# Experts: the selecting matrix, the token weights' rows and the bias rows filled up from 24 to 128 rows

### Which function is being tuned?

```python
logits = x @ router_w + router_b
top_w, sel = jax.lax.top_k(logits, 2)
top_w = jax.nn.softmax(top_w, axis=-1)
tok_w = zeros((T, 8)).at[arange(T)[:, None], sel].add(top_w)
def body(acc, (Wgu, bgu, Wd, bd, w_e)):        # scanned over 8 experts
    gate, up = jnp.split(x @ Wgu + bgu, 2, axis=-1)     # 2 x 256
    act = (up + 1.0) * gate * sigmoid(1.702 * gate)
    return acc + (act @ Wd + bd) * w_e[:, None]
```

### What was edited?

The tiles `choose`, `bias3`, `b3`, `b3_hi` and both `w3T` get 128 rows in place of 24. The host fills the arrays for `choose` and the bias with zero rows. Both `w3T` tiles are set to zero once, by VectorE, at the start of the stage; after that the copy of each chunk writes their first 24 rows, as before. The two pieces of `choose` are transferred and copied with 128 rows. The transposes that make the 24 rows out of `w3` stay as they were.

```diff
-        choose = sb("choose", ROWS, E * P, dt=F32R)
+        choose = sb("choose", P, E * P, dt=F32R)
...
-        w3, bias3 = sb("w3", P, NT * ROWS, dt=F32R), sb("bias3", ROWS, D, dt=F32R)
-        w3T = [sb(f"w3T{i}", ROWS, CHUNK, dt=F32R) for i in range(2)]
-        b3, b3_hi = sb("b3", ROWS, D), sb("b3_hi", ROWS, D, dt=F32R)
+        w3, bias3 = sb("w3", P, NT * ROWS, dt=F32R), sb("bias3", P, D, dt=F32R)
+        w3T = [sb(f"w3T{i}", P, CHUNK, dt=F32R) for i in range(2)]
+        b3, b3_hi = sb("b3", P, D), sb("b3_hi", P, D, dt=F32R)
...
-                    rows = ROWS if kind == "choose" else P
-                    sp.dma_start(stage[p % 4][0:rows, :], dram["moe_" + kind][:, k * PIECE:(k + 1) * PIECE]
+                    sp.dma_start(stage[p % 4][:, :], dram["moe_" + kind][:, k * PIECE:(k + 1) * PIECE]
...
                 dve.wait_ge(s["b1"], 1)
+                for i in range(2):
+                    v.tensor_scalar(heads(w3T[i][:, :], NT), over(core.ident, NT), 0.0, None, ALU.mult).then_inc(s["empty"], 1)
+                dve.wait_ge(s["empty"], 2)
...
-                            v.scalar_tensor_tensor(out=bias3[:, :], in0=b3_hi[:, :].bitcast(F32), scalar=core.low[0:ROWS, :],
+                            v.scalar_tensor_tensor(out=bias3[:, :], in0=b3_hi[:, :].bitcast(F32), scalar=core.low,
...
-                                    v.tensor_copy(choose[:, piece], src[0:ROWS, :]).then_inc(s["choose"], 1)
+                                    v.tensor_copy(choose[:, piece], src[:, :]).then_inc(s["choose"], 1)
...
-                        v.tensor_copy(w3T[par][:, :], bank[7][0:ROWS, P:P + CHUNK]).then_inc(s["w3T"], 1)
+                        v.tensor_copy(w3T[par][0:ROWS, :], bank[7][0:ROWS, P:P + CHUNK]).then_inc(s["w3T"], 1)
...
-    r["moe_down_b3"] = np.concatenate([b, b, b])
+    r["moe_down_b3"] = np.concatenate([b, b, b, np.zeros((P - 3 * EXPERTS, D), np.float32)])
...
-    r["moe_choose"] = np.concatenate([chosen, chosen, 0 * chosen]).astype(np.float32)
+    r["moe_choose"] = np.concatenate([chosen, chosen, np.zeros((P - 2 * EXPERTS, EXPERTS * P))]).astype(np.float32)
```

More of the change, by code:

```diff
@@ L929, in experts @@
         names = ("w_hi w_lo x_hi x_lo h_hi h_lo sq_hi sq_lo const_r b_hi b3 lnv b1 ch sq ssq rstd xn router gap half tokw w3_hi w3 w3T_ps w3T "
-                 "d_hi d_lo choose up gelu hid by_w weighted g_hi g_lo down out chain_a chain_b")
+                 "d_hi d_lo choose empty up gelu hid by_w weighted g_hi g_lo down out chain_a chain_b")
         s = {n: core.sem("moe_" + n) for n in names.split()}
```

### What does the profiler show before the change?

How to read it: one execution, slowest core, us unless ns; L and a number is a source line. 1 busy time by engine, 2 the same in 40 slices (tenths; PEclk the granted TensorE clock), 3 DMA queues, 4 the chain that set the end, 5 groups by cost and what they waited for, 6 DMA issues and landing times. The chain is left out here.

```text
span 3095.2 us, 53093 instructions
## 1 busy us (share of the span) xinstructions
PE 2735.2 (88%) x14540; PEld 2273.8 (73%) x14540; DVE 2234.8 (72%) x6775; ACT 2053.1 (66%) x4409; POOL 1137.1 (37%) x1368
## 2 busy tenths in 40 slices
PE   8789999999999998799999999988886777676766
PEld 6578888888888887688888888865664556555555
DVE  4366676676676673666766667675568999999997
ACT  1255655655655553667676676676587999898986
POOL 0033443443443443455656655512302232222221
PEclk9899999999999999899999999998997888787878
DMA  8433323323323321100000000000000000000000
GB/s 323 129 71 74 78 63 73 77 63 73 77 63 73 77 64 40 57 1 0 0 0 0 0 0 0 0 0 0 0 0 1 4 9 6 8 6 8 6 9 14
DMA packets 100893, 119.65 MB, mean 39 GB/s; under 512 B 18597, under 2 KB 93629, under 8 KB 100654
## 3 DMA queue, kind: packets, MB, share of 16 engines
q1 hardware_dynamic: 100350, 117.47, 14.4%
q10 hardware_dynamic: 432, 0.99, 0.1%
HBM read 38.18 MB, written 4.72 MB: 14 GB/s over the span
## 5 line engine op out<-in xcount | busy, mean ns | idle before, releaser
L959 POOL TENSOR_TENSOR moe_g_lo<-moe_hid,moe_g_hi 128x384 fp32r<-128x384 f32 x384 | 385.7, 1009 | 312.0 <-ACT moe_g_hi L1115 233.0
L1211 DVE SCALAR_TENSOR_TENSOR moe_hid<-banks,moe_up_b,moe_gel 128x384 f32<-128x384 f32 x384 | 236.3, 615 | 168.3 <-ACT moe_gel L1107 168.0
L1107 ACT ACTIVATE moe_gel<-banks,moe_up_b 128x384 f32<-128x384 f32 x384 | 223.3, 581 | 181.2 <-PE banks L1012 173.7
L569 PE MATMUL banks<-att_u_hi,att_m_lo 128*128 128x288 f32 x1024 | 331.1, 323 | 2.2 <-DVE att_z L836 0.8
L570 PE MATMUL banks<-att_u_hi,att_m_hi 128*128 128x288 f32 x1024 | 302.0, 295 | 0.0
L571 PE MATMUL banks<-att_u_lo,att_m_hi 128*128 128x288 f32 x1024 | 300.9, 294 | 0.0
L518 POOL TENSOR_TENSOR att_zs<-att_z 128x576 f32<-128x576 f32 x128 | 201.4, 1594 | 191.7 <-ACT att_z L734 126.1
L1010 PE MATMUL banks<-moe_x_hi,moe_w_lo 128*128 128x384 f32 x768 | 267.5, 348 | 0.8 <-DVE moe_hid L1211 0.8
L1012 PE MATMUL banks<-moe_x_hi,moe_w_hi 128*128 128x384 f32 x768 | 259.0, 337 | 0.0
L1011 PE MATMUL banks<-moe_x_lo,moe_w_hi 128*128 128x384 f32 x768 | 258.2, 336 | 0.0
L1219 DVE TENSOR_TENSOR moe_hid<-moe_hid,banks 128x384 f32<-128x384 f32 x384 | 213.0, 555 | 54.1 <-PE banks L1020 24.6
(11 more groups left out here) (367 smaller groups left out, 8202.4 us busy)
## 6 DMA issues: line engine op xcount, KB each, us to landing
x<-in_x SPq DMA_DIRECT2D x32, 858.0 KB, 4.6
att_kk<-att_k_hi SPq DMA_DIRECT2D x256, 72.0 KB, 2.1
att_kk<-att_k_lo SPq DMA_DIRECT2D x256, 72.0 KB, 2.1
att_qq<-att_q_hi SPq DMA_DIRECT2D x256, 72.0 KB, 2.1
att_qq<-att_q_lo SPq DMA_DIRECT2D x256, 72.0 KB, 2.1
out_tokens<-pat_final SPq DMA_DIRECT2D x24, 192.0 KB, 2.1
fold_w<-in_att_w SPq DMA_DIRECT2D x1, 2048.0 KB, 17.8
moe_stage<-in_moe_up SPq DMA_DIRECT2D x8, 256.0 KB, 3.3
```

The lines of the kernel that those rows point to most:

```text
L569: mm(out, w["m_lo"][:, m], u_hi[:, of_head(h)], start=h == 0, stop=False)
L959: nc.gpsimd.tensor_tensor(g_lo[e % 2][:, half_], hid[e % 2][:, half_], g_hi[e % 4][:, half_].bitcast(F32), ALU.subtract).then_inc(s["g_lo" ...
L1107: f(gel[c][:, :], bank[2 * c][:, 0:CHUNK], ACT.Gelu_apprx_sigmoid, bias=up_b[:, 4 * e + c:4 * e + c + 1]).then_inc(s["gelu"], 1)
L1211: v.scalar_tensor_tensor(out=rows, in0=bank[2 * c + 1][:, 0:CHUNK], scalar=up_b1[:, m:m + 1], in1=gel[c][:, :], op0=ALU.add, op1=ALU.mult) ...
```

### How fast was the old version?

| | |
|---|---|
| time, median of three runs | 3098.57 us |
| the profiled execution: its own time | 3097.1 us |
| its span | 3095.2 us |
| granted TensorE clock, mean over the span | 0.938 |
| busy share of the span: TensorE, VectorE, ScalarE, GpSimd | 88%, 72%, 66%, 37% |
| experts, 24 chunks: first and last start of the bias matmul | 1272.1 and 2007.4 us |

### What was predicted before the run?

The prediction took TensorE to bound the experts' stage: 72 us of border cost saved, less 12 us of grown waits and about 1 us at the start, net about 58 us, gave 3040 us, range 3024 to 3062 us.

### Faster or slower?

Faster: a run takes 1.2% less time than it did.

| | before | after |
|---|---|---|
| time, median (range; 4 runs each) | 3098.53 us (3097.7 to 3099.34) | 3062.81 us (3058.59 to 3065.14) |
| ratio to before, 95% interval | | 0.9883 (0.9866 to 0.99) |
| span of the profiled execution (its own time 3063.41 us) | 3095.2 us | 3061.6 us |
| first and last start of the bias matmul | 1272.1 and 2007.4 us | 1272.8 and 1973.6 us |
| from the first to the last | 735.3 us | 700.8 us |

The kernel is faster by 36 us, 1.2%, 0.8 us above the range of the prediction. Nearly all of it, 34.5 us, lies in the 24 chunks of the experts: the stage starts 0.7 us later, and what follows is unchanged.

The account below looks back on a forecast made before the run.

Parts of the forecast that it names:

- What bounds the stage: Experts' stage before: TensorE claimed as the bound, busy 758.95 of 760 us; VectorE 521.79, ScalarE 517.91, GpSimd 449.17.
- The price of a border: Around each selecting matmul: four intervals take 1.10 us against 0.70 us, so 0.40 us beyond its stream.
- one half of a pair kept for the transposes: Transposes follow one selecting matmul in eight with a 24-column tile; half its part stays, cutting 77 us to 72 us.
- What is given back: TensorE's waits for VectorE's hidden product, 60 times and 11.7 us before, were to grow near norm and router, costing 12 us.
- A slip of the sum: Net gain stated as about 58 us, from 72 us of borders, 12 us of waits and about 1 us at the start.
- The averages that the prediction set against each other: Per chunk of the experts' stage: other engines get 28.9 us in place of 32.0, against 22 us of VectorE or ScalarE work.
- all 192 matmuls: Every selecting matmul of the experts' stage was to save 0.40 us, 77 us together.
- The start: At the start, zero fills and the selecting matrix's wider pieces were to cost about 1 us.
- The way to slower: Denser stream costs TensorE its full clock; at 0.9 the stage's 688 us become 764, about 3104 us; slower: chance 0.03.

### Why the prediction missed its range

The main cause of the outcome: the eight selecting matmuls of a chunk, which take 24 rows of the array among matmuls that take all 128, cost TensorE 0.40 us each at their borders (the change to 24 rows and back), 73 us in 24 chunks, and filled up to 128 rows they cost only their stream, 0.175 us; but about half of that came back as waits of TensorE for banks that ScalarE and VectorE free too late, so that 36 us remained. ScalarE is held by its norm block (a logarithm, an exponential and two table loads), VectorE by its router work (the search for the two largest logits and the building of the token weights). The product of gelu and up part, which VectorE makes and TensorE waits for, is called the hidden product. The numbers that show it: with the norm's functions replaced by copies, its table loads left out and the router work cut, a chunk of the padded kernel took 28.51 us; with the same norm edit and the router blocks moved behind the hidden product, a chunk of the unpadded one took 31.55 us; as they are, they take 30.26 and 31.96 us.

- **What bounds the stage.** The prediction took TensorE as the limit of the experts' stage in the kernel before. Right: with the norm's functions replaced by copies, its table loads left out and the router blocks moved, the kernel before won only 10.3 of the 735.3 us between its first and last bias matmul.
- **The price of a border.** The prediction read 0.40 us per selecting matmul from the distances between starts: four intervals took 1.10 us in place of 0.70 us, and both loads, into 24 rows and back into 128, stood idle 0.25 and 0.19 us without a wait that the trace shows. Right: the same four intervals now take 0.70 us and the loads start with the matmul ahead. It is the change of rows that costs, as the prediction had it: in the kernel before, a selecting and the bias matmul in a row, both of 24 rows, cost 0.40 us together. And 3.04 us per chunk between the two kernels without waits agrees with the 3.0 us predicted (7.5 pairs of borders, one half of a pair kept for the transposes). The load itself is hardly longer for more rows, 181 ns with 24 and 188 ns with 128. The Trainium skill, TensorEngine Tiling (Array Packing), section Key Properties, says that "Changing tiling mode (not just tile) drains the TensorE"; the trace agrees, and puts 0.40 us on the way there and back between a 24-row and a full tile.
- **What is given back: the step that failed.** The prediction said that TensorE's waits for the hidden product "will grow where the norm and the router are squeezed in; I take 12 us for that". The mechanism and both places were right, the size was not, and it had no working behind it. In the usual chunk the waits cost 0.41 us before (31.96 - 31.55) and 1.75 us after (30.26 - 28.51), 1.34 us more, so 32 us in 24 chunks. The distances of the first three chunks and of one later one are longer still, by 5.4 us together (0.8 us before), which adds 5 us: 37 us where 12 were taken. This last part is a mechanism that the prediction did not have: in these four chunks small VectorE instructions run beside GpSimd and take 0.88 to 1.03 us in place of 0.18 us (the last section). Over the 23 distances between the first and the last bias matmul it is 69.9 us of borders less 30.8 and 4.6 us, which makes the 34.5 us measured. A slip of the sum changes nothing: 72 - 12 - 1 is 59 us, and not 58. The averages that the prediction set against each other (28.9 us per chunk against 22 us of work in VectorE or ScalarE) say nothing of a stretch in which ScalarE makes no gelu for 3.8 us (two table loads of 1.28 us among it), with only two pairs of banks to run ahead into. TensorE's load stood idle 0.22 us there before the change and 0.89 us after.
- **Where the saving lies decides what it is worth.** The prediction multiplied 0.40 us by all 192 matmuls. With the selecting matmuls of experts 1 and 2 taken back to 24 rows, just ahead of the wait at expert 3, the kernel lost 3.8 us; with those of experts 3 and 7 it lost 22.5 us. Both edits bring back 19 us of borders; the usual chunk took 0.11 us more with the first, and the second came at 0.80 us per chunk, with a further 0.78 us in 11 of 23 chunks from the hold between GpSimd and VectorE.
- **How the giving back is shared.** With the norm block's table loads gone and copies in place of its functions, a chunk of the changed kernel fell from 30.26 to 29.30 us; with VectorE's router work cut as well, to 28.51 us. So 0.96 us per chunk belong to ScalarE and 0.79 us to VectorE. Moving VectorE's blocks behind the hidden product, with the same work, won 0.03 us in the usual chunk: the selecting matmul then waited for its bank, 0.28 and 0.50 us of idle time at two of its loads.
- **The start.** The wider pieces and the zero fills were put at 1 us; the first bias matmul starts 0.7 us later.
- **The way to slower.** The prediction feared a lower clock from the denser stream. The granted clock stayed at 1.00 in the stage, 2.4 GHz, even in the kernel with the router work cut, where TensorE is busy for 664.41 of 665 us.

### What carries over to other kernels?

A matmul that uses fewer rows of the array than its neighbours costs, beyond its stream, the distance that the starts around it show; if zeros can fill its operands once, outside the loop, that cost goes. Before multiplying a saving by its count, go through the loop from one small wait of that engine to the next: a wait that is already there, 0.2 us here, marks a place where what is saved ahead of it, back to the last event that the other engine waits for, is mostly given back (0.69 of 0.80 us at expert 3). Waits can also come up where there were none: the one in expert 5, 0.43 us, was not in the trace before. To show what is given back, lift the waits in both kernels, not only in the new one.

### What did the runs show that was not expected?

One later chunk of the changed kernel takes 0.77 us more than 30.26 us, its first three take 1.4 to 1.9 us more, and most chunks take 0.78 us more where experts 3 and 7 are at 24 rows. The timeline of after shows the later one, in the build of the token weights (GpSimd and VectorE):

```profile
1714.68 0.18 DVE L1295 TENSOR_TENSOR moe_pick<-moe_pick,moe_w_b 128x24 f32<-128x24 f32 x1
...
1714.87 1.01 POOL L958 TENSOR_TENSOR moe_g_lo<-moe_hid,moe_g_hi 128x384 fp32r<-128x384 f32 x1 [0.61 <-ACT moe_g_hi L1114]
1714.89 1.03 DVE L1297 TENSOR_TENSOR moe_tokw<-moe_tokw,moe_pick 128x24 f32<-128x24 f32 x1
...
1716.50 0.19 PEld L1009 LDWEIGHTS banks<-moe_x_hi,moe_w_lo 128*128 128x128 f32 x1 [1.22 <-DVE moe_hid L1213]
```

and, for comparison, the same instructions of a usual chunk of the same kernel:

```profile
1624.08 1.06 POOL L958 TENSOR_TENSOR moe_g_lo<-moe_hid,moe_g_hi 128x384 fp32r<-128x384 f32 x1 [0.62 <-ACT moe_g_hi L1114]
1624.09 0.18 DVE L1297 TENSOR_TENSOR moe_tokw<-moe_tokw,moe_pick 128x24 f32<-128x24 f32 x1
...
1624.92 0.19 PEld L1009 LDWEIGHTS banks<-moe_x_hi,moe_w_lo 128*128 128x128 f32 x1 [0.42 <-DVE moe_hid L1213]
```

An addition of 24 columns takes 0.18 us, or 1.03 us where it starts 0.02 us behind GpSimd's subtraction: it then ends only as GpSimd's ends (1715.92 and 1715.88 us), and TensorE's next wait grows from 0.42 to 1.22 us. In the usual chunk both records start within 0.01 us, GpSimd's still first, and the addition is not held; which of the two comes first on the chip can't be read from starts so close. Hundredths of a microsecond decide 0.8 us of the chunk. In the first three chunks it is two instructions, this addition (0.88 to 0.89 us) and, ahead of it, the cast of the found indices:

```profile
1283.30 1.01 POOL L958 TENSOR_TENSOR moe_g_lo<-moe_hid,moe_g_hi 128x384 fp32r<-128x384 f32 x1 [0.44 <-ACT moe_g_hi L1114]
1283.34 1.01 DVE L1279 CAST moe_chosen<-moe_index 128x24 f32<-128x24 uint32 x1
```

In the kernel before both take 0.18 to 0.19 us in all 24 chunks. With the router blocks moved the addition takes 0.18 us in every chunk, and the long chunks are gone. Such a hold could also make the spread of the runs, 6.5 us with the change and 15 us with experts 3 and 7 at 24 rows, against 1.6 us in four runs of the kernel before and 3.4 us in ten; but the kernel with the router work cut spreads by 5.9 us without such chunks in its stage, so that this stays open. The Trainium skill, SBUF — State Buffer, section Who interferes with whom, says that a VectorE instruction with two SBUF inputs contends with a GpSimd instruction that reads SBUF. The same page of the Trainium skill, section SBUF: two separate sides, adds that whichever of the two starts first keeps the port pair for its whole instruction, and the other fully blocks. The held addition agrees with both, with 1.03 against 0.18 us and its end at GpSimd's end; that the first to start wins is not shown by the usual chunk, where GpSimd's record starts first by at most 0.01 us and VectorE is not held.
